# Norm, routing and attention set-up joined into one program, the choice of tokens moved into the first heads

## The edit

Norm, routing and attention become one phase with one block. In the diff `xin`, `xn` and `xts` are views of the buffer `shifted` that the heads use later, and the small routing tiles are views of other attention buffers. The position projections, the split of the weights and the projection of the first batch run between the batches of the norm; the gate softmax runs between the first heads' position scores; the rounds of max, index and replace are issued at five instructions for every four heads from head 1 on (`picks_at`). Three iterations (`EARLY`) stand ahead of the hardware loop in place of one. Batches are laid out so that a partition's four tokens are contiguous in memory. `kn` shares the second query buffer. The picks stay in SBUF for the experts, and `ffn_d` is written with noughts after the first gathers of the expert phase.

```diff
-def norm_phase(nc, x, gate_w, ident_d, xn_d, xt_d, scores_t):
...
-def route_phase(nc, ident_d, first_row_d, scores_t, picks_d, probs_d, ffn_d):
...
-def attention_phase(nc, w, consts, xt_d, xs_d, att_d, sums_d):
+def attention_phase(nc, x, gate_w, w, consts, xn_d, xt_d, xs_d, att_d, sums_d, picks, chosen):
...
+    EARLY = 3
...
+        flat = shifted[:, :, :, :].rearrange("p k t s -> p (k t s)")
+        xin, xn, xts = (flat[:, k * NS * TT * D:(k + 1) * NS * TT * D] for k in range(1, 4))
...
-        kn = m.sb("kn", [P, S])
...
+        def picks_at(i, kk):
+
+            n = i * BH + kk if isinstance(i, int) and i < EARLY else 0
+            return range(5 * (n - 1) // 4, 5 * n // 4) if n else ()
...
+                def load_x(b):
+                    sp.dma_start(xin[:, b % NS], x[b].rearrange("(p t) d -> p t d", t=TT)).then_inc(x_in[b % NS], 16)
...
+                for b in range(B):
+                    store_xn(b)
+                    if b + NS < B:
+                        load_x(b + NS)
+                    if b:
+                        store_xt(b - 1)
...
+                def pick(n):
+
+                    k, j = divmod(n, 6)
+                    h, eight = j % 2, slice(8 * k, 8 * k + 8)
+                    wait(dve, taken[h], 3 * k + j // 2)
+                    if j < 2:
+                        dve.max(best[:, h, eight], rows[:, h]).then_inc(taken[h], 1)
+                    elif j < 4:
+                        dve.max_index(where[:, h, eight], best[:, h, eight], rows[:, h]).then_inc(taken[h], 1)
+                    else:
+                        dve.match_replace(rows[:, h], best[:, h, eight], rows[:, h], -1.0).then_inc(taken[h], 1)
...
+                dve.wait_ge(by_token, 1)
+                dve.tensor_reduce(top, g3, AX_X, ALU.max).then_inc(step, 1)
...
+                dve.tensor_tensor(p3, p3, inv.unsqueeze(2).to_broadcast(over_experts), ALU.mult).then_inc(step, 1)
                 add(0, 0, 0)
+                dve.wait_ge(by_expert, 1)
+                dve.tensor_copy(rows[:, :, :], tp[:, :, :]).then_inc(row, 1)
...
+                        for n in picks_at(i, kk):
+                            if n < 6 * (CAP // 8):
+                                pick(n)
+                            elif n == 6 * (CAP // 8):
+                                list_tokens()
+
+                for i in range(EARLY):
+                    body(i)
+                with dve.Fori(EARLY, ITERS - 1) as i:
+                    body(i)
+                body(ITERS - 1)
...
+                pe.wait_ge(gate_in, 32)
+                for b in range(B):
+                    turn_batch(b)
+                    if b:
+                        score(b - 1)
+                    if b == 2:
+                        pe.wait_ge(const_in, 16 * CONST_LOADS)
+                    if b in (2, 3):
+                        project_positions(b - 2)
+                    if 6 <= b < 6 + NG8 // 2:
+                        pe.wait_ge(p_low, DC)
+                        spread_positions(2 * (b - 6))
+                        spread_positions(2 * (b - 6) + 1)
...
+                    if b == B - 3:
+                        pe.wait_ge(v_ready, 2)
+                        project_q(0, 0)
+                    if b == B - 2:
+                        pe.wait_ge(q_kept, 2)
+                        project_k(0, 0)
+                score(B - 1)
...
-                sp.dma_start(picks[:, :, :].rearrange("p b e -> p (b e)"), picks_d).then_inc(lists_in, 16)
-                sp.dma_start(probs[:, :, :].rearrange("p b e -> p (b e)"), probs_d).then_inc(lists_in, 16)
                 load_w(0)
+                sp.wait_ge(cleared, 1)
+                for g in range(NG):
+                    rows = ffn_d[g * GB * S:(g + 1) * GB * S].rearrange("(p k r) d -> p k (r d)", p=P, r=TT)
+                    sp.dma_start(rows, zero[:, :].unsqueeze(1).to_broadcast([P, GB * S // P // TT, TT * D])).then_inc(zeroed[g], 16)
...
+                    if e == 0:
+                        wait_alone(pool, zeroed[g], 16)
```

More of the change, by code:

```diff
@@ L104, in shape_constants @@
     return sinusoid, ident, first_row, spread
-def norm_phase(nc, x, gate_w, ident_d, xn_d, xt_d, scores_t):
+def attention_phase(nc, x, gate_w, w, consts, xn_d, xt_d, xs_d, att_d, sums_d, picks, chosen):
+    sin_d, ident_d, first_row_d, spread_d = consts
     NS = 4
     PACK = P // 4
[L111 to L266, removed]
@@ L436, in attention_phase @@
         osb = m.sb("osb", [P, 2, QH, P])
-        xp = m.ps("xp", [P, 2, S])
-        sp_ = m.ps("sp", [P, 2, S])
+        rows = m.sb("rows", [P, 2, S])
+        best = m.sb("best", [P, 2, CAP])
+        first_row = m.sb("first_row", [P, 2])
+        scores_t = pt[:, 0:2]
+        probs = pt[:, 2:4].rearrange("p h (t r) -> p h t r", t=TT)
+        small = osb[:, :, :, :].rearrange("p k h t -> p (k h t)")
+        top, den, inv = (small[:, k * P:(k + 1) * P] for k in range(3))
+        gw = small[:, 3 * P:3 * P + DC * (2 * PACK - NE)].rearrange("p (c n) -> p c n", c=DC)
+        stats = small[:, 4 * P:4 * P + NS * TT * 6].rearrange("p (n t k) -> p n t k", n=NS, t=TT)
+        mv = small[:, 5 * P:5 * P + NS * TT * 2].rearrange("p (n t k) -> p n t k", n=NS, t=TT)
+        sd = small[:, 6 * P:6 * P + NS * TT].rearrange("p (n t) -> p n t", n=NS)
+        rstd = small[:, 6 * P + NS * TT:6 * P + 2 * NS * TT].rearrange("p (n t) -> p n t", n=NS)
+        eps = small[:, 7 * P:7 * P + 1]
+        where = chosen[:, :].bitcast(U32).rearrange("p (h r) -> p h r", h=2)
+        token = picks[:, :].bitcast(F32).rearrange("p (h r) -> p h r", h=2)
+        quad = m.ps("quad", [P, 2, 2, S])
+        xp, sp_ = quad[:, 0], quad[:, 1]
         tp = m.ps("tp", [P, 2, S])
+        gate = sp_.rearrange("p h (t r) -> p h t r", t=TT)
+        g3 = gate.rearrange("p h t (b e) -> p (h t b) e", e=NE)
+        p3 = probs.rearrange("p h t (b e) -> p (h t b) e", e=NE)
+        qn_k = qn[:, 1]
         op = m.ps("op", [P, S])
@@ L444, in attention_phase @@
         bias_k, bias_p = vectors[:, 1], vectors[:, 2]
+        gate_in = m.sem("gate_in")
+        padded = m.sem("padded")
+        eps_set = m.sem("eps_set")
+        x_in = [m.sem(f"x_in{s}") for s in range(NS)]
+        stat = m.sem("stat")
+        aggr = m.sem("aggr")
+        root = m.sem("root")
+        recip = m.sem("recip")
+        normed = m.sem("normed")
+        turned = m.sem("turned")
+        copied = m.sem("copied")
+        scored = m.sem("scored")
+        kept = m.sem("kept")
+        xn_stored = [m.sem(f"xn_stored{s}") for s in range(NS)]
+        xt_stored = [m.sem(f"xt_stored{s}") for s in range(NS)]
+        by_token = m.sem("by_token")
+        step = m.sem("step")
+        exped = m.sem("exped")
+        by_expert = m.sem("by_expert")
+        row = m.sem("row")
+        taken = [m.sem(f"taken{h}") for h in range(2)]
+        listed = m.sem("listed")
+        back = m.sem("back")
+        picked = m.sem("picked")
         const_in = m.sem("const_in")
@@ L512, in values_at, with lists_at @@
             return (kk // H + 1, half) if half is not None and not (last and kk // H + 1 >= 2) else None
+        def picks_at(i, kk):
+            n = i * BH + kk if isinstance(i, int) and i < EARLY else 0
+            return range(5 * (n - 1) // 4, 5 * n // 4) if n else ()
+        def lists_at(i, kk):
+            return isinstance(i, int) and i == EARLY - 1 and kk == H + 1
         def of_slot(kk):
@@ L574, in _ @@
                     write_x(0, k)
+                    if k == 2:
+                        for n in range(NS):
+                            sp.wait_ge(xn_stored[n], 16 * (B // NS))
+                            sp.wait_ge(xt_stored[n], 16 * (B // NS))
                     if k:
                         read_x(0, k - 1)
+                load_xt(1)
                 def body(i):
@@ L670, in _, with find_root, copy_turned, keep_positions @@
             def _(act):
-                act.wait_ge(const_in, 16 * CONST_LOADS)
-                for c in range(DC):
+                act.wait_ge(eps_set, 1)
+                def find_root(b):
+                    act.wait_ge(aggr, (b + 1) * TT)
+                    act.activation(sd[:, b % NS], mv[:, b % NS, :, 1], ACT.Sqrt, bias=eps).then_inc(root, 1)
+                def copy_turned(b):
+                    act.wait_ge(turned, b + 1)
+                    wait(act, xt_stored[b % NS], b // NS * 16)
+                    wait(act, scored, b - NS + 1)
+                    act.activation(xts[:, b % NS].rearrange("p c (q t) -> p c q t", t=TT),
+                                   quad[:, b % 2].rearrange("p c (t q) -> p c q t", t=TT), ACT.Copy).then_inc(copied, 1)
+                def keep_positions(c):
                     act.wait_ge(p_full, c + 1)
                     act.activation(kc[:, c, 0], (mp, op)[c][:, :], ACT.Identity, bias=bias_p[:, c:c + 1]).then_inc(p_high, 1)
-                act.activation(wqkv[:, 0], wst[:, 0:3], ACT.Copy).then_inc(w_high, 1)
-                for g in range(1, NG8, 2):
```

(221 more changed lines are left out.)

185 lines of the change are left out of this document (41 added, 144 removed).

## The computation

```python
xn = _layernorm(x)
# attention
q, k, val = heads(xn @ Wq + bq), heads(xn @ Wk + bk), heads(xn @ Wv + bv)
pos = (_sinusoid_pos_emb(S, D) @ Wp + bp).reshape(S, H, P).transpose(1, 0, 2)
content = einsum('bhsp,bhtp->bhst', q + u, k)
position = _relative_shift(einsum('bhsp,htp->bhst', q + v, pos))
att = einsum('bhst,bhtp->bhsp', softmax((content + position) / sqrt(16)), val)
att = att.transpose(0, 2, 1, 3).reshape(B, S, D) @ Wo + bo
# experts
probs = softmax(xn @ gate_w, axis=-1).transpose(0, 2, 1)
g, m = top_k(probs, 128)
h = gelu(einsum('nekd,edf->nekf', xn[m], w1)) @ w2
ffn = zeros.at[m].add(g[..., None] * h).astype(bfloat16)
out = x + att + ffn
```

## Where the time went without the edit

| | us |
|---|---|
| median of 3 runs | 5596.04 (5587.12 to 5601.33) |
| profiled execution, its own time | 5576.56 |
| its span | 5574.8 |

### Profiler output for the unedited kernel

How to read it: one execution, slowest core, us unless ns; L and a number is a source line. 1 busy time by engine, 2 the same in 40 slices (tenths; PEclk the granted TensorE clock), 3 DMA queues, 4 the chain that set the end, 5 groups by cost and what they waited for, 6 DMA issues and landing times. The chain is left out here.

```text
span 5574.8 us, 128257 instructions
## 1 busy us (share of the span) xinstructions
PE 5069.4 (91%) x42412; PEld 3767.3 (68%) x42412; DVE 3622.7 (65%) x8007; ACT 3461.4 (62%) x5116; POOL 1459.9 (26%) x1064
## 2 busy tenths in 40 slices
PE   6299999999999999999999999979999999999755
PEld 2166666666666666666666666668988888888744
DVE  7578878877877877888878888843333333333233
ACT  3078877877877877887877888834443444444211
POOL 1112112111111111111111211134444444444365
PEclk9589999999999999999989999989999999999887
DMA  9399999999999999999999999933223232222398
GB/s 361 147 344 350 336 323 339 332 323 324 337 325 325 341 316 327 331 332 335 336 312 333 344 338 339 352 92 59 45 57 57 45 59 56 52 53 41 79 301 253
DMA packets 321258, 1358.98 MB, mean 244 GB/s; under 512 B 41760, under 2 KB 136608, under 8 KB 188192
## 3 DMA queue, kind: packets, MB, share of 16 engines
q1 hardware_dynamic: 262176, 1249.12, 65.4%
q0 software_dynamic: 53760, 83.92, 8.2%
q10 hardware_dynamic: 4608, 16.78, 0.8%
HBM read 691.94 MB, written 657.72 MB: 242 GB/s over the span
## 5 line engine op out<-in xcount | busy, mean ns | idle before, releaser
L823 DVE CUSTOM_DVE_ANT_0 att_shifted<-att_sp,att_shifted 128x512 f32<-128x512 f32 x2048 | 1328.6, 684 | 252.1 <-PE att_sp L978 219.5
L709 ACT ACTIVATE att_shifted<-att_shifted,att_mn 128x512 f32<-128x512 f32 x2048 | 1359.6, 717 | 74.5 <-issue 74.2
L704 ACT ACTIVATE att_xo<-att_xp 128x1024 f32<-128x1024 f32 x1024 | 1048.9, 1024 | 539.1 <-PE att_xp L966 538.7
L833 DVE COPY att_pt<-att_tp 128x512 f32<-128x512 f32 x1536 | 1012.9, 686 | 284.1 <-PE att_tp L999 283.8
L999 PE MATMUL att_tp<-att_ident,att_shifted 128*128 128x128 f32 x8192 | 1145.9, 284 | 0.9 <-DVE att_pt L833 0.4
L999 PEld LDWEIGHTS att_tp<-att_ident,att_shifted 128*128 128x128 f32 x8192 | 898.5, 143 | 304.9 <-issue 291.4
L1260 DVE TENSOR_TENSOR ffn_hp<-ffn_hf,ffn_hp 128x512 fp32r<-128x512 f32 x512 | 354.8, 693 | 924.4 <-ACT ffn_hf L1227 924.3
L1225 ACT ACTIVATE ffn_hp<-ffn_up 128x512 fp32r<-128x512 f32 x512 | 306.5, 599 | 925.2 <-PE ffn_up L1318 925.1
L966 PE MATMUL att_xp<-att_pos,att_qv 64*128 64x512 f32 x2048 | 852.0, 456 | 9.0 <-ACT att_xo L704 8.9
L1292 PE MATMUL ffn_yp<-ffn_w2p,ffn_hp 128*128 128x256 f32 x6144 | 830.5, 285 | 28.1 <-DVE ffn_w2p L1268 22.9
L1292 PEld LDWEIGHTS ffn_yp<-ffn_w2p,ffn_hp 128*128 128x128 f32 x6144 | 807.2, 193 | 68.6 <-issue 29.3
(11 more groups left out here) (113 smaller groups left out, 5005.0 us busy)
## 6 DMA issues: line engine op xcount, KB each, us to landing
xs_d<-att_xo SPq DMA_DIRECT2D x512, 1026.0 KB, 9.1
att_shifted<-xs_d SPq DMA_DIRECT2D x512, 1024.0 KB, 8.6
norm_xin<-in_L_attn_x_dram POOLq DMA_DIRECT2D x32, 512.0 KB, 7.7
xn_d<-norm_xn SPq DMA_DIRECT2D x32, 512.0 KB, 8.0
xt_d<-norm_xts SPq DMA_DIRECT2D x32, 512.0 KB, 8.8
ffn_d<-route_zero SPq DMA_DIRECT2D x8, 2048.0 KB, 21.1
att_xf<-xt_d SPq DMA_DIRECT2D x32, 512.0 KB, 8.9
att_d<-att_osb SPq DMA_DIRECT2D x512, 32.0 KB
```

What stands on the lines that cost most here:

```text
L704: act.activation(xo[:, kk % NW, 2 * half:2 * half + 2, 1:S + 1], xp[:, :, :], ACT.Copy).then_inc(x_out, 1)
L709: act.activation(shifted[:, kk % NX, t], shifted[:, kk % NX, t], ACT.Exp, bias=mn[:, kk % NX, t:t + 1], scale=-1.0).then_inc(exp_done, 1)
L823: dve.tensor_tensor_reduce(out=shifted[:, kk % NX, t], in0=sp_[:, t % 2], in1=shifted[:, kk % NX, t], scale=-0.25, scalar=-NEG, op0=ALU.ad ...
L833: dve.tensor_copy(pt[:, t], tp[:, t % 2]).then_inc(t_out_dve, 1)
```

## Measured

The kernel now needs 2.0% more time.

The changed kernel takes 5716.59 us (median of 4 runs, 5703.97 to 5720.38) against 5598.68 us for the kernel before beside it: ratio 1.0203, 95% interval 1.0171 to 1.0236. It is slower by 2%; 5460 us was forecast. The profiled execution spans 5715.3 us, 140.5 us more than before; the medians differ by 118 us, since the profiled execution of the kernel before was one of its shortest (5576.56 us).

The account below looks back on a forecast made before the run. Serial work ahead of the heads, a transfer-limited norm, and heads with DMA and TensorE at 98% bound the kernel. 5596 - 140 + 25 - 10 - 3 = 5468 us, leaned down to 5460; range 5428 to 5492 us.

Parts of the forecast that it names:

- an earlier start: Ahead of the heads: overlapping the serial work brings the first addition from 298 us to near 157 us, 140 us earlier.
- the selection's cost: In about 77 heads: 96 selection instructions, 62 us, move in, taking VectorE to nearly 99% busy; 25 us counted as lost.
- the saved loop turns: Hardware loop of the heads: two turns fewer give back up to 16 us of TensorE idle; 10 us counted.
- the saved list loads: Expert phase: saves about 3 us of list loading.
- a VectorE too full in the three early iterations together with noughts that delay the first gathers of tokens: Early 96 heads fall behind over 1.4 us each and noughts delay expert gathers: about 5615 us; chance of slower 0.02.
- The norm was to end near 130 us: Norm, ahead of the heads: limited by transfers at 1.5 MB a batch, ending near 130 us despite set-up work put between.
- the stretch from the last batch to the first addition: Behind the norm: first heads' position scores, their round trip through memory and the gate softmax, put at 25 to 30 us.

## Afterwards

### Why the prediction was wrong

**The main cause: the scratch of the heads' round trip moved in memory.** Each head writes about 1 MB of position scores to the scratch `xs_d` and reads 1 MB back, and the DMA queues are busy 97% of the time over the heads. The change dropped two tensors of 128 KB ahead of `xs_d`, so that it lay 256 KB lower, and the rate over the heads fell from 332 to 312 GB/s. The 512 heads took 3550 us instead of 3337, 213 us more. With the two tensors declared again and left unused, the changed kernel took 5477.48 us instead of 5716.59, at 333 GB/s and 3325 us for the heads. With the same two tensors moved behind the scratch, the old kernel took 5803.42 us instead of 5603.95, at 310 GB/s. With only the tensors behind `xs_d` shifted back the changed kernel stayed at 5707.27 us, and moving the SBUF buffer of the shifted scores by 2 KB in the old kernel changed nothing (5601.69 us). Over all eight profiles the heads took 3324 to 3376 us with the scratch in its old place and 3547 to 3578 us with it lower.

That is shown for the place of the scratch. How the place acts is not shown. The Trainium skill, DMA: Bandwidth & Descriptors, under latency and other measured facts, tells of copies that lose up to half their rate at row pitches of large powers of two, and infers aliasing of memory channels. Here the pitch never changed and only the base did, and no run here shows the mechanism.

**The step that failed: the sum had no term for the rate of the transfers.** The prediction summed an earlier start, the selection's cost, the saved loop turns and the saved list loads. It read that DMA limits the heads (share 0.98) and still took the round trip's rate as fixed. Of the two removed memory tensors, the lists of picks and of probabilities, it counted only the loads saved, 3 us; that a declaration ahead of the scratch was gone cost 213 us over the heads. The one way that it saw to a slower kernel was a VectorE too full in the three early iterations together with noughts that delay the first gathers of tokens. That was not what happened: the loss is in every iteration, at 112 to 116 additions in each 200 us from 400 to 2000 us where there were 119 to 130, and the stretch behind the heads took 1942 us against 1939.

**The start of the heads: right in kind, about half in size.** Forecast was a first addition of content scores at 157 us, 140 us earlier; it came at 222 us, 75.6 us earlier. Two terms were too small. The norm was to end near 130 us; its last batch was copied out at 182.6 us, against 136.6 before. ScalarE's copy of the last batch, before first:

```profile
135.60 1.02 ACT L223 ACTIVATE norm_xts<-norm_tp 128x1024 f32<-128x1024 f32 x1 [1.76 <-PE norm_tp L262]
```

```profile
181.61 1.02 ACT L486 ACTIVATE att_shifted<-att_quad 128x1024 f32<-128x1024 f32 x1 [5.80 <-PE att_quad L810]
```

In the timelines each engine takes its work in the order of the program, and a projection put between two batches ties TensorE, VectorE and ScalarE into one chain: TensorE turned batches 27 to 31 10 to 12 us apart instead of about 4. The timeline of PE in the changed kernel shows the turning of three such batches, each waiting 4 to 5 us for VectorE, with a projection between them:

```profile
146.41 1.09 PE L810 MATMUL att_quad<-att_ident,att_shifted 128*128 128x128 f32 x8 [4.06 <-DVE att_shifted L630]
147.43 3.55 PE L819 MATMUL att_tp<-att_shifted,att_osb 128*32 128x512 f32 x4
150.91 1.70 PE L863 MATMUL att_mp<-att_wqkv,att_xt 128*128 128x256 f32 x12
156.60 1.09 PE L810 MATMUL att_quad<-att_ident,att_shifted 128*128 128x128 f32 x8 [3.99 <-DVE att_shifted L630]
...
167.83 1.82 PE L810 MATMUL att_quad<-att_ident,att_shifted 128*128 128x128 f32 x8 [5.06 <-DVE att_shifted L630]
```

In the kernel with the scratch back in its old place, moving the projections alone behind the last batch ended the norm at 147.6 us instead of 178.5 and brought the first addition from 218.5 to 199.2 us. The spread of the positions between batches 6 and 9 seems to do the same (four batches at about 8 us in the timeline); no run moved it. The other term is the stretch from the last batch to the first addition, put at 25 to 30 us; it took 40 us (182.6 to 222.1), with the gate softmax and its exponential ahead of the addition.

**The selection: forecast 25 us lost, about 3 us seen.** With the scratch in its old place and the selection still inside the heads, the selection runs from 230 to 717 us. The additions in the 400 us from 300 to 700, in the kernel before and then in that kernel (time, count, granted clock, DMA share, GB/s):

```profile
300.00:700.00 400.00, 21.16 (x254) 0.97 1.00 347
```

```profile
300.00:700.00 400.00, 20.70 (x252) 0.98 0.99 338
```

Two additions fewer of 254 are half a head, about 3 us, which is no more than such counts vary: the old kernel with one SBUF buffer moved has 255. VectorE is indeed as full as forecast, 97% to 98% busy in each 100 us from 300 to 600, but a full VectorE did not turn into lost time: the DMA share is 0.99 over the 400 us, and TensorE is 99% busy up to 600 us.

**The loop turns: forecast 10 us gained, not settled.** TensorE's idle time by issue fell from 112 to 55 us with the scratch in its old place, far more than the 16 us of two turns. The heads were only 12 us shorter (3325 against 3337 us), and the old kernel's heads took 3376 us in the profile with one SBUF buffer moved, at the same median. So 10 us can be neither shown nor excluded, and no run took the turns and the selection apart.

**In sum:** with the scratch back in place the change gives 5477.48 us, inside the range of 5428 to 5492 us that was forecast, but partly by offset. Between the profiles the gain is 103 us: the earlier start is worth 80 us instead of 140, the heads gave 12 us instead of costing 15, and the stretch behind them was 11 us shorter, within what it varies between profiles (1918 to 1944 us). The medians give 126 us, since the profiled execution of the kernel before was one of its shortest.

### What to carry to other kernels

Where a stretch is limited by transfers through a scratch in memory, the scratch's address can matter as much as the code: here dropping two tensors declared ahead of it cost more than the whole change gained. So compare addresses before and after, and undo the shift with an unused tensor before judging the rest. The sign in this profile is a DMA share that holds or rises while GB/s fall, in every iteration alike. Longer waits for the transfers are not enough as a sign, as they rose here at an undiminished rate too (from 22.9 to 111.1 us with the scratch in its old place). Work put between the steps of a pipeline of engines that each work in order is free only if it doesn't make one engine's next step wait for another's extra work.

### What the runs showed of the hardware that was not expected

The rate of an unchanged pair of 1 MB transfers, one writing the scratch and one reading it, depends on where the scratch lies: 327 to 334 GB/s over the heads in four kernels with it at byte 50,675,712, 309 GB/s 128 KB lower, 310 to 312 GB/s in three kernels with it 256 KB lower. All three bases are multiples of 16 KB, and the layout within the scratch is the same. From issue to landing the write takes 12.0 to 12.1 us in the four kernels with the lower bases, and 9.1 to 10.9 us in four with the old one; the read hardly differs (8.9 to 9.4 against 8.6 to 8.7). Which rule links address and rate is open; only three places were tried, and the results' tensors stood in their old place in every kernel with the high rate.
